# Two-layer cross-attention and mixture of experts: the first tile of every expert at fixed rows, loaded before the schedule is known

### What is the reference?

```python
x = x + _L0_xattn_ref(_layernorm(x), ctx, bias, ...)   # 16 heads, 77 keys
x = x + _L0_ffn_ref(_layernorm(x), ...)                # 8 experts, hidden 256
x = x + _L1_xattn_ref(_layernorm(x), ctx, ...)         # 16 heads and a dense feed-forward of 512
x = x + _L1_ffn_ref(_layernorm(x), ...)                # 8 experts, hidden 512

# _L0_ffn_ref
probs = softmax(xf @ Wr); topk_p, topk_i = top_k(probs, 2); topk_p /= sum(topk_p)
h = silu(einsum('td,edh->teh', xf, W1)) * einsum('td,edh->teh', xf, W3)
out = einsum('ted,te->td', einsum('teh,ehd->ted', h, W2), gate)

# _L1_ffn_ref
scores = xf @ Wr + br; router_weights = softmax over the two highest scores
h = gelu(einsum('td,edp->etp', xf, W1) + b1)
out = einsum('te,etd->td', router_weights, einsum('etp,epd->etd', h, W2) + b2)
```

### Which lines change?

The first eight tiles of each expert stage are now rows 0 to 127 of the eight regions, one for each expert, whatever the counts; the schedule covers the tiles from the ninth on. When token tile 13 (counted from 0) is ranked, VectorE counts the experts that already have 128 rows from the thirteen token tiles before it; with all eight, the sync engine waits for the scatters of those thirteen token tiles alone, otherwise for all sixteen. It then loads the eight tiles. TensorE and VectorE use fixed expert numbers for them and wait for the schedule at the ninth. The gate arithmetic moves behind the first tiles, two weight copies of layer 1 move ahead of the end of routing, and the filler in layer 1 goes from 24 products to 8.

```diff
@@ sync engine
+                sp.wait_ge(filled[l], 16 * FILLS)
+                sp.wait_ge(m["room"], m.count("room", 4))
+                arrived = sp.value_load(room[l][0:1, at(0)], min_val=80, max_val=512)
+                sp.wait_ge(sent[SNAP % PB], sent_count(l, SNAP))
+                for t in range(SNAP + 1, NT):
+                    sp.wait_ge(sent[t % PB], arrived)
+                for j in range(E):
+                    sp.dma_start(xs[j][:, :], rows[l][j * REGION:j * REGION + P, :]).then_inc(xs_in[j], 16)
+
                 sp.wait_ge(m["sched"], m.count("sched", 1))
...
-                first = [first_row(j) for j in range(EARLY)]
+                first = [first_row(E + j) for j in range(EARLY)]
                 for t in range(NT - PB, NT):
                     sp.wait_ge(sent[t % PB], sent_count(l, t))
-                sp.wait_ge(filled[l], 16 * FILLS)
-                for j in range(NJ):
+                for j in range(E, NJ):
@@ ScalarE, expert stage
-                    n, k = (j - 2) // 2, (j - 2) % 2
+                    n, k = (j - 6) // 2, (j - 6) % 2
@@ VectorE, where a token tile is placed (both layers)
+                if a is A[1] and t == SNAP + 1:
+                    first_rows(1)
                 dve.tensor_tensor(rsel[s], oh[s], RANK...)
...
+                if a is A[1] and t == SNAP + 1:
+                    arrivals(1)
+
+            def first_rows(l):
+                dve.tensor_scalar(held[:, :], RANK[0:1, :], float(P), None, ALU.is_ge).then_inc(M[l]["room"], 1)
+
+            def arrivals(l):
+                m = M[l]
+                dve.wait_ge(m["room"], m.count("room", 1))
+                dve.reduce_sum(room_n[:, 0:1], held[:, :], AX).then_inc(m["room"], 1)
+                dve.wait_ge(m["room"], m.count("room", 2))
+                dve.tensor_scalar(room_n[:, 1:2], room_n[:, 0:1], float(E), -32.0, ALU.is_ge, ALU.mult).then_inc(m["room"], 1)
+                dve.wait_ge(m["room"], m.count("room", 3))
+                dve.tensor_scalar(room[l][:, :], room_n[:, 1:2], float(sent_count(l, NT - 1)), None, ALU.add).then_inc(m["room"], 1)
@@ VectorE, drain1: the margins of layer 1 taken before the last payload
+                    if t == NT - 1:
+                        margins()
                     payload(1, t)
@@ VectorE, schedule: tiles beyond the first of each expert
-                dve.tensor_scalar(cnt_i[:, :], MD[0:1, 2 * P + E:2 * P + 2 * E], float(P - 1), None, ALU.add)...
+                dve.tensor_scalar(cnt_i[:, :], MD[0:1, 2 * P + E:2 * P + 2 * E], -1.0, 0.0, ALU.add, ALU.max)...
...
-                dve.tensor_copy(sched[l][:, 1, :], rf2[:, :]).then_inc(m["sched"], 1)
-
+                dve.tensor_scalar(sched[l][:, 1, :], rf2[:, :], float(P), None, ALU.add).then_inc(m["sched"], 1)
+
+            def gates(l):
...
@@ VectorE, expert stage
+            def weights(j):
+                m = M[1]
+                expert.append(j if j < E else dve.value_load(sched[1][0:1, 0, at(j)], min_val=0, max_val=E - 1))
...
                 for j in range(NJ + 3):
+                    if j == 2:
+                        gates(l)
@@ VectorE, end of layer 1's routing
                     for i in range(NT + 2, NT + 6):
+                        if i == NT + 4:
+                            dve.wait_ge(ld["moe1"], WEIGHTS1)
+                            weights(0)
+                            weights(1)
                         drain1(i)
@@ TensorE, expert stage
-                pe.wait_ge(m["sched"], m.count("sched", 1))
-                expert = [pe.value_load(sched[l][0:1, 0, at(0)], min_val=0, max_val=E - 1)]
+                expert = [0]
...
-                        if t + 1 < NJ:
+                        if t + 1 < E:
+                            expert.append(t + 1)
+                        elif t + 1 < NJ:
+                            if t + 1 == E:
+                                pe.wait_ge(m["sched"], m.count("sched", 1))
                             expert.append(pe.value_load(sched[l][0:1, 0, at(t + 1)], min_val=0, max_val=E - 1))
...
-                    keep_busy(24, TP[1])
+                    keep_busy(8, TP[1])
                 moe(l)
```

More of the change, by code:

```diff
@@ L87, in bass_xattn_moe_two_layers @@
     EARLY = 3
+    SNAP = NT - 4
     assert XB >= NT // 2 and XB % YB == 0 and D == P and H * HD0 == P and G * 4 * HD0 == P and F0 * 2 == F1 == 512 and TPB == 4 and FF == 512
@@ L237, in bass_xattn_moe_two_layers @@
         real = sb("real", [1, NJR])
+        held = sb("held", [1, E])
+        room_n = sb("room_n", [1, 2])
+        room = [sb("room0", [1, 1], I32), sb("room1", [1, 1], I32)]
         need_n = sb("need_n", [1, YB])
@@ L288, in bass_xattn_moe_two_layers @@
         MOE1 = ["wup"]
-        ONCE = {"margin": 2, "cnt": 1, "plan": 9, "sched": 1, "g1": 1, "gates": 6, "zero": 1}
+        ONCE = {"margin": 2, "cnt": 1, "plan": 9, "sched": 1, "g1": 1, "gates": 6, "zero": 1, "room": 4}
         PRO0 = {"ctxT": 1, "ctxTs": 1, "k": 1, "ksq": 1, "kr": 13, "krs": 1, "kn": 1, "khi": 1,
@@ L421, in _ @@
                         sp.wait_ge(m["back"], m.count("back", j - XB + 1))
-                    sp.dma_start(xs[k][:, :], rows[l][bass.ds(first[j], P), :]).then_inc(xs_in[k], 16)
+                    sp.dma_start(xs[k][:, :], rows[l][bass.ds(first[j - E], P), :]).then_inc(xs_in[k], 16)
                     if j + EARLY < NJ:
@@ L472, in _ @@
             pool.iota(dest[:, :, :].rearrange("p (b t) k -> p b (t k)", b=NBATCH), [[2 * SEQ, NBATCH], [1, 2 * TPB]], base=0, channel_multiplier=2 * TPB)
-            pool.iota(jidxi[:, :], [[1, NJR]], base=0, channel_multiplier=0).then_inc(const, 1)
+            pool.iota(jidxi[:, :], [[1, NJR]], base=-E, channel_multiplier=0).then_inc(const, 1)
             pool.wait_ge(const, 2)
@@ L810, in moe @@
                         act.copy(xsT[j % 2], MA[:, 0:P]).then_inc(m["xsT"], 1)
-                    n, k = (j - 2) // 2, (j - 2) % 2
+                    n, k = (j - 6) // 2, (j - 6) % 2
                     if l == 1 and 0 <= n < NT // 2:
-                        if j == 2:
+                        if j == 6:
                             act.wait_ge(m["gates"], m.count("gates", 3))
@@ L1094, in step0 @@
                     dve.wait_ge(a["rank"], a.count("rank", t + 1))
+                    if t == SNAP + 1:
+                        first_rows(0)
                     dve.tensor_tensor(rsel[s], oh[s], RANK.unsqueeze(1).to_broadcast([P, 2, E]), ALU.mult).then_inc(a["rsel"], 1)
@@ L1112, in step0 @@
                     dve.scalar_tensor_tensor(slot[t % PB], topi[s][:, 0:2], float(REGION), slotf[s], ALU.mult, ALU.add).then_inc(a["slot"], 1)
+                if i - 8 == SNAP + 1:
+                    arrivals(0)
                 if i == 3:
@@ L1180, in place, with margins @@
                 dve.scalar_tensor_tensor(slot[t % PB], topi[s][:, 0:2], float(REGION), slotf[s], ALU.mult, ALU.add).then_inc(a["slot"], 1)
+                if a is A[1] and t == SNAP + 1:
[10 more added lines that the diff above has]
+                dve.tensor_scalar(room[l][:, :], room_n[:, 1:2], float(sent_count(l, NT - 1)), None, ALU.add).then_inc(m["room"], 1)
+            def margins():
+                dve.wait_ge(A[1]["top"], A[1].count("top", NT))
+                dve.tensor_tensor(margin[:, :], top[:, :, 1], top[:, :, 0], ALU.subtract).then_inc(M[1]["margin"], 1)
             def payload(l, t):
@@ L1388, in schedule @@
                 m = M[l]
-                dve.wait_ge(A[l]["top"], A[l].count("top", NT))
-                dve.tensor_tensor(margin[:, :], top[:, :, 1], top[:, :, 0], ALU.subtract).then_inc(m["margin"], 1)
                 if l == 0:
+                    dve.wait_ge(A[l]["top"], A[l].count("top", NT))
+                    dve.tensor_tensor(margin[:, :], top[:, :, 1], top[:, :, 0], ALU.subtract).then_inc(m["margin"], 1)
                     dve.wait_ge(m["margin"], m.count("margin", 1))
@@ L1394, in schedule @@
                 dve.wait_ge(m["cnt"], m.count("cnt", 1))
-                dve.tensor_scalar(cnt_i[:, :], MD[0:1, 2 * P + E:2 * P + 2 * E], float(P - 1), None, ALU.add).then_inc(m["plan"], 1)
+                dve.tensor_scalar(cnt_i[:, :], MD[0:1, 2 * P + E:2 * P + 2 * E], -1.0, 0.0, ALU.add, ALU.max).then_inc(m["plan"], 1)
                 dve.wait_ge(m["plan"], m.count("plan", 1))
@@ L1429, in schedule @@
                 dve.scalar_tensor_tensor(need[l][:, :], need_n[:, :], 16.0, need_base[:, l, :], ALU.mult, ALU.add).then_inc(m["gates"], 1)
+            expert = []
+            def weights(j):
+                m = M[1]
+                expert.append(j if j < E else dve.value_load(sched[1][0:1, 0, at(j)], min_val=0, max_val=E - 1))
+                if j >= WB:
+                    dve.wait_ge(m["up"], m.count("up", j - WB + 1))
+                dve.tensor_copy(wup[j % WB], w1b[:, expert[j], :]).then_inc(m["wup"], 1)
             def moe(l):
                 m = M[l]
[L1433 to L1446, removed]
+                schedule(l)
+                if l == 0:
```

(17 more changed lines are left out.)

### What did one profiled run look like?

One profiled execution on the slowest core, in us unless ns is written; L12 is line 12 of the kernel. 1 busy time (PEld: TensorE's weight loads), 2 busy tenths in 40 slices (PEclk: granted clock), 3 DMA queues, 4 the chain that ended last, 5 costly groups with the idle time before them and its releaser, 6 DMA issues.

```text
span 493.7 us, 11437 instructions
## 1 busy us (share of the span) xinstructions
PE 460.6 (93%) x3345; PEld 394.6 (80%) x3345; DVE 366.2 (74%) x1224; ACT 233.3 (47%) x578; POOL 298.7 (61%) x378
## 2 busy tenths in 40 slices
PE   6569999999998799999789999999999789999996
PEld 6458888889986467766568889888898789999995
DVE  7786898989986334343578999999999756767654
ACT  3226766666654655555524352443525116544431
POOL 7534677878855347777533576767776433576661
PEclk9678999999999899999989999999999979999999
DMA  7229999910000123321561311000000012322107
GB/s 219 27 55 380 338 337 339 361 46 23 24 23 21 54 61 98 92 62 44 171 184 54 106 34 33 28 16 13 23 11 21 25 44 65 89 83 67 38 30 255
DMA packets 48974, 49.31 MB, mean 100 GB/s; under 512 B 12701, under 2 KB 34680, under 8 KB 48915
## 3 DMA queue, kind: packets, MB, share of 16 engines
q1 hardware_dynamic: 43419, 39.73, 25.9%
q0 software_dynamic: 4544, 8.44, 5.3%
q10 hardware_dynamic: 952, 0.43, 0.4%
HBM read 20.97 MB, written 28.35 MB: 100 GB/s over the span
## 4 chain that ended last, share of the span: by engine, by line
PE 79%; DVE 8%; ACT 4%; DMA 3%; issue 3%; POOL 2%; SPq 1%; POOLq 0%; DVEq 0%; ACTq 0%
PE ps L1893 8%; PE ps L1699 8%; PE ps L1874 7%; PE ps L1826 7%; PE ps L1802 5%; PE ps L1880 5%; PE ps L1595 4%; PE ps L1778 3%; PE ps L1816 3%; PE ps L1828 3%; PE ps L1514 2%; PE ps L1598 2%; POOL ys L606 2%; PE ps L1672 2%; PE ps L1904 2%
## 5 line engine op out<-in xcount | busy, mean ns | idle before, releaser
L606 POOL DMA_INDIRECT ys<-ysbs,backs x78 | 77.0, 987 | 53.1 <-issue 22.3
L568 POOL TENSOR_TENSOR pp<-pp,rden 128x1232 f32<-128x1232 f32 x15 | 33.8, 2250 | 33.5 <-DVE x L1271 28.9
L549 POOL TENSOR_TENSOR qr<-qsm,mhalf 128x16 f32<-128x16 f32 x16 | 47.3, 2957 | 7.2 <-DVE qsm L990 7.1
L1454 DVE TENSOR_TENSOR big<-big,ps 128x256 f32<-128x256 f32 x39 | 16.4, 421 | 45.9 <-ACT big L823 45.9
L542 POOL DMA_INDIRECT rows<-pays,slots x32 | 33.2, 1038 | 24.1 <-DVE slots L1112 13.4
L577 POOL DMA_INDIRECT rows<-pays,slots x32 | 32.8, 1025 | 20.2 <-DVE slots L1293 10.0
L828 ACT ACTIVATE big<-big 128x512 f32<-128x512 f32 x39 | 24.6, 630 | 38.4 <-PE ps L1893 31.4
L1874 PE MATMUL ps<-region_b,xsT 128*128 x78 | 41.4, 613 | 0.0
L1880 PE MATMUL ps<-xsT,wups 128*128 128x128 f32 x312 | 41.3, 275 | 0.0
L1893 PE MATMUL ps<-w2b,big 128*128 x312 | 41.1, 275 | 0.0
L1459 DVE TENSOR_TENSOR big<-ps,b1T 128x512 f32<-128x512 f32 x39 | 27.0, 692 | 19.0 <-PE ps L1880 18.8
(11 more groups left out here) (314 smaller groups left out, 1265.6 us busy)
## 6 DMA issues: line engine op xcount, KB each, us to landing
rows<-empty SPq DMA_DIRECT2D x68, 258.0 KB, 4.5
xs<-rows SPq DMA_DIRECT2D x78, 64.5 KB, 1.8
region_b<-in_L_ffn_W_dram SPq DMA_DIRECT2D x2, 1024.0 KB, 9.7
yb_all<-ys SPq DMA_DIRECT2D x16, 128.0 KB, 2.4
region_a<-in_L_ffn_W_dram SPq DMA_DIRECT2D x8, 256.0 KB, 4.1
w2b<-in_L_ffn_W_dram SPq DMA_DIRECT2D x8, 256.0 KB, 4.5
keys<-ys SPq DMA_DIRECT2D x8, 256.0 KB, 5.9
ys<-ysbs,backs POOLq DMA_INDIRECT x78
```

What stands on the lines that cost most here:

```text
L549: pool.tensor_tensor(qr[s], qsm[s], mhalf[:, 0:H], ALU.pow).then_inc(a["qr"], 1)
L568: pool.tensor_tensor(p3, p3, rden[s].unsqueeze(2).to_broadcast([P, H, KEYS]), ALU.mult).then_inc(a["norm"], 1)
L606: pool.indirect_dma_start(ys[l][:, :], bass.IndirectOffsetOnAxis(backs[:, j % XB:j % XB + 1], 0), ysb[j % YB], None, bounds_check=2 * T - ...
```

### How long did it take before?

| what | value |
|---|---|
| median of 3 runs | 496.84 us (494.89 to 501.49) |
| the profiled execution: its own time, and its span | 495.7 us, 493.7 us |
| TensorE busy | 460.6 us (93%) |
| VectorE busy | 366.2 us (74%) |
| GpSimd busy | 298.7 us (61%) |
| ScalarE busy | 233.3 us (47%) |

### What was expected?

The prediction took only the filler to hold layer 1's expert start: 4.7 us gained, less 0.7, 1.0 and 0.4, leaves 2.6, plus 0.2 in layer 0. From 496.0 it took 2.8: about 493.2 us, range 489.5 to 497.0.

### What happened to the run time?

New time over old: 0.9936, so faster.

| | before | after |
|---|---|---|
| median of 14 runs each | 495.74 us | 491.82 us |
| ratio to before, 95% interval | | 0.9936 (0.9918 to 0.9955) |
| profiled execution, its own time and its span | 495.7, 493.7 us | 491.26, 489.3 us |
| TensorE busy | 460.6 us | 455.3 us |
| VectorE busy | 366.2 us | 366.4 us |

What follows compares the result with a forecast made beforehand.

Steps and rivals of the forecast that it cites:

- Only the filler holds the start, 4.7 us sooner: Layer 1's expert start: with eight tiles already in SBUF, cutting the filler to a third ends it 4.7 us sooner.
- Two weight copies ahead of the last routing: 0.7 us: Layer 1 routing: two 0.43 us copies precede the last tile's routing, where VectorE had 0.3 us to spare; costs 0.7 us.
- The clock comes back 6 us after the filler begins, so 2.5 us of expert work run at half speed, 1.0 us: Layer 1's expert start: TensorE's clock returns some 6 us after the filler begins; first 2.5 us at half speed, costing 1.0 us.
- Gate arithmetic and row test: 0.4 us: Gate arithmetic, moved into the filling pipeline, and the new row test together cost 0.4 us.
- Layer 0: 0.2 us: Layer 0's expert start: the first transposed tile's copy waits for ScalarE's folds and table load anyway; earlier tiles gain 0.2 us.
- The slower case of the prediction: Layer 1: some expert lacks 128 rows after thirteen tiles, loads wait for all sixteen, TensorE idles; about 499 us.

### Why was the prediction right, and where its terms were off?

The prediction was 493.2 us, 2.8 us less than before; measured were 491.82 us against 495.74, and 3.2 us by the ratio of 0.9936. The mechanism was as predicted. The sum came close partly by luck, since its terms were off on both sides.

**Main cause: layer 1's experts start sooner because the filler before them is shorter, and it can be shorter because the first tiles no longer wait for the last scatter.** With the filler put back to 24 products the changed kernel took 494.29 us against 494.13 of the kernel before beside it (ratio 0.9997); with the short filler alone in the kernel before it took 494.84 us (1.0018). Neither half gains; together they gave 0.9936. With both, but the first loads of layer 1 made to wait for all sixteen scatters, the kernel took 494.83 us (1.0015). In the trace, the time from the last count product to the first down products of layer 1 went from 13.53 to 10.14 us, and the 3.39 us were still there when the last tiles ran.

**"Only the filler holds the start, 4.7 us sooner": right.** The filler took 3.76 us instead of 8.47, a difference of 4.71 us. The prediction estimated 0.22 us for a piece at half speed, 3.5 us for 16; they took 3.6 us on the chain of waits. Without any filler the median was lower still, 489.02 us (0.9903), and the first down products came 6.61 us after the count product instead of 10.14, so in the changed kernel too the filler and not the data holds the start.

**"Two weight copies ahead of the last routing: 0.7 us": too much, 0.2 us.** The part from the last residual to the count product went from 3.81 to 4.00 us, and to 3.99 us in the two kernels with the copies and another filler (24 products, and none). The prediction's own figures, twice 0.43 us less 0.3 us to spare, give 0.56 us and not 0.7. The lines, first before, then after:

```profile
393.19 0.15 DVE L1156 TENSOR_SCALAR veD<-mvD 128x1 f32<-128x1 f32 x1
393.26 0.16 DVE L1174 TENSOR_TENSOR rsel<-oh,ps 128x16 f32<-128x16 f32 x1
394.11 0.23 DVE L1229 SCALAR_TENSOR_TENSOR scr<-ps,rsD,br_bc 128x8 f32<-128x8 f32 x1 [0.29 <-POOL rsD L556]
```

```profile
391.72 0.15 DVE L1172 TENSOR_SCALAR veD<-mvD 128x1 f32<-128x1 f32 x1
392.46 0.17 DVE L1192 TENSOR_TENSOR rsel<-oh,ps 128x16 f32<-128x16 f32 x1
392.95 0.23 DVE L1268 SCALAR_TENSOR_TENSOR scr<-ps,rsD,br_bc 128x8 f32<-128x8 f32 x1
```

The copies pushed the instruction behind them (rsel) by 0.67 us, less than twice 0.43, because they follow each other without a gap. The scores (scr), which had waited for GpSimd before, came only 0.31 us later: the spare time was real, and about as large as predicted. Another 0.11 us came back behind them; the last payload's first instruction took 0.41 us instead of 0.62, for a reason that the runs do not show.

**"The clock comes back 6 us after the filler begins, so 2.5 us of expert work run at half speed, 1.0 us": the mechanism was right, the duration was not, and the cost was 1.3 us in this trace.** The clock was low until 404.5 us, which is 9.6 us after the filler began and not 6, so some 5.7 us of expert work ran at half speed. At the prediction's own rate (1.0 us for 2.5) that would have cost 2.3 us. From the first transpose of a tile to the first down products it took 4.92 us before and 6.18 after. TensorE was busy 3.67 of the 4.92 us and 5.73 of the 6.18: the same work took 2.1 us longer at the lower clock, and 0.8 us of that fell into idle time that the filling of the pipeline had anyway. The longer low phase is no accident of one execution: over all executions on one chip the mean granted clock was 0.9736 in the kernel before (31), 0.9733 with the filler put back (12), 0.9692 in the changed kernel with only layer 0's early loads undone (8), and 0.9665 with the short filler alone (10). By these means the clock was low for about 26, 26, 30 and 33 us of an execution (estimates: twice the missing share, times the time).

**"Gate arithmetic and row test: 0.4 us": nothing that the trace shows.** The gates ran from 402.89 to 404.09 us, while TensorE worked on the up products of the second and third tile until 405; the first down products came right behind these, not behind VectorE.

**"Layer 0: 0.2 us": right in kind, 0.1 us in the trace, and against the profiled execution.** ScalarE's table load, for which the first tile has to wait, ended 0.13 us sooner in the changed kernel than in the kernel before. The profiled execution was 1.5 us ahead by the end of layer 0's experts all the same, because a fall of the clock there was absent. With layer 0's early loads undone the kernel took 491.20 us (0.9944), no different from the changed kernel within the intervals, and the fall was absent there too. In seven profiled executions it was present in four and absent in three, in kernels with and without the early loads.

**The sum by what was measured.** In layer 1, 4.7 us less 0.2 and 1.3 leave 3.2 us, the gain by the ratio; layer 0's 0.1 us lies within the noise. The prediction charged 0.5 us too much for the copies and 0.4 for gates and row test, and 0.3 too little for the clock.

**The slower case of the prediction was not met.** It was that some expert lacks its 128 rows after thirteen token tiles, so that the first loads wait for all sixteen and the filler is too short to bridge to them. All eight experts had their rows in time. Made to wait like that in layer 1, the kernel took 494.83 us (1.0015): 0.7 us above the kernel before, where about 3 us had been predicted. TensorE did idle, for 3 us, at the lower clock, but its filler had ended 4.7 us sooner, and the first tile was transposed 6.99 us after the count product, against 8.61 before.

### What carries over to other kernels?

Filler that keeps an engine busy through a wait becomes a cost of its own once the wait is gone; change both together, and test each half alone, since either can measure as nothing. When work is moved ahead of a chain, compare the time by which it pushes the next instruction, and not the sum of its own durations, with the idle time in front of the instruction that the chain needs. And before a microsecond that turns up away from the change is put down to it, look at the granted clock in that place over several executions.

### What did the runs show of the hardware?

In all seven profiled executions TensorE's clock was at one of two levels, 0.50 or 1.00 of full speed, in every quarter microsecond of the first 486 except those in which it changed. The Trainium skill (TensorE: Matmul & The Clock Gate, section "What's actually happening") names the same two, 1.2 and 2.4 GHz, and says that the low one is the default and activity lifts it. On the two levels the traces agree; on what lifts the clock, the next paragraph has what they show.

How long it stayed low was not in proportion to how long TensorE had been idle. At layer 1's experts it was low for 6.8 us in three executions (the kernel before, the changed kernel with 24 filler products, and with none), for 10.2 us in two (the changed kernel, and with layer 0 undone), and for 13.7 us in two (the short filler alone, and the loads behind all scatters, where TensorE idled for 3 us in the middle). With no filler the clock came back as early as with 24 products, so that filler was not what brought it back; what decides between 6.8 and 10.2 us these runs do not settle.

The clock also varied between executions of one and the same kernel. In the 31 executions of the kernel before on one chip the mean granted clock was 0.969 in six (495.0 us on average), 0.972 in nine (494.0 us), 0.975 or 0.976 in fourteen (493.8 us) and 0.979 in two (493.1 us). The profiled execution of the kernel before, at 0.969, is one of those with a low clock. The Trainium skill says (TensorE: Matmul & The Clock Gate, section "What's actually happening") that when the clock rises varies from run to run with one and the same kernel. These 31 executions agree with that, as far as a mean can tell. The 3.4 us at the lower clock at layer 0's experts, present in four profiled executions and absent in three, are a fall that comes or stays away, of which the section does not speak.
